# First stage: TensorE's order inside a slot of the state scan

## The diff under test

Only the order in which TensorE issues its work in a slot changes; no instruction is added or removed. In slots 9 to 15 the experts' step goes ahead of `add_up`; in slot 8 it stays behind. `dt_project` (dt's projection, which waits for ScalarE's copy of the projection) goes from behind `add_up` in slot 7 to ahead of `add_up` in slot 8. `choice_turn` in slot 7 goes from ahead of `add_up` to behind it.

```diff
                     project(i + 1) if n == 7 and prep else None
-                    choice_turn(i - 1) if n == 7 and post else None
+                    dt_project(i + 1, 1 - par) if n == 8 and prep else None
+                    if post and n > 8:
+                        experts(i - 1, n - 8, not prep)
                     if n:
                         add_up(i, n - 1)
                     elif post:
                         add_up(i - 1, NST - 1)
+                    choice_turn(i - 1) if n == 7 and post else None
                     if tail and n < 2:
                         experts(i - 2, 8 + n)
                     if prep:
                         x_half(i + 1) if n == 2 else None
                         convolve(i + 1) if n == 3 else None
                         z_half(i + 1) if n == 4 else None
-                        dt_project(i + 1, 1 - par) if n == 7 else None
                     gate_logits(i - 1) if n == 5 and post else None
-                    if post and n >= 8:
-                        experts(i - 1, n - 8, not prep)
+                    if post and n == 8:
+                        experts(i - 1, 0, not prep)
```

## What the kernel has to compute

```python
# mixer: D_INNER = 256, 16 states
xz = x_bf @ in_proj_w.T ; x_in, z = split(xz)
x_conv = silu(causal_depthwise_conv(x_in))
proj = x_conv @ x_proj_w.T                    # dt_raw | B | C
delta = softplus(dt_raw @ dt_proj_w.T + dt_proj_b)
h = exp(delta * A) * h + (delta * u) * B      # scan over the tokens, 16 states
y = sum over states of h * C
out = ((y + x_conv * D_skip) * silu(z)) @ out_proj_w.T
# experts, on layernorm(x + out): the one expert with the largest logit
logits = xf @ Wg + bg ; idx = argmax(softmax(logits))
h = gelu(xf @ W1[e] + b1[e]) ; y = h @ W2[e] + b2[e]
```

## Baseline

| what | value |
| --- | --- |
| time, median of 3 runs | 3816.54 us |
| profiled execution, its own time | 3813.07 us |
| its span | 3811.3 us |
| mean granted clock of TensorE | 0.952 |
| PE busy | 3323.9 us (87%) |
| DVE busy | 2706.4 us (71%) |
| POOL busy | 2780.0 us (73%) |
| ACT busy | 2209.2 us (58%) |

### Its profile

One profiled execution on the slowest core, in us unless ns is written; L12 is line 12 of the kernel. 1 busy time (PEld: TensorE's weight loads), 2 busy tenths in 40 slices (PEclk: granted clock), 3 DMA queues, 4 the chain that ended last, 5 costly groups with the idle time before them and its releaser, 6 DMA issues. The chain is left out here.

```text
span 3811.3 us, 68315 instructions
## 1 busy us (share of the span) xinstructions
PE 3323.9 (87%) x25505; PEld 2335.0 (61%) x25505; DVE 2706.4 (71%) x4099; ACT 2209.2 (58%) x4247; POOL 2780.0 (73%) x1790
## 2 busy tenths in 40 slices
PE   3788888888887999999999999999999999557786
PEld 1344444444444687778878877777877877435553
DVE  4888888888895666766677667766676666784541
ACT  5788888888873455555555555555555555114443
POOL 3777777777773788887888788878887888006886
PEclk9999999999998999999999999999999999887887
DMA  3000000001000000000000000000000000103444
GB/s 125 28 28 33 28 28 33 28 28 33 28 29 7 11 7 4 4 7 7 7 2 7 7 7 2 7 7 7 2 7 7 7 4 4 37 6 68 85 83 71
DMA packets 75448, 88.60 MB, mean 23 GB/s; under 512 B 17696, under 2 KB 56224, under 8 KB 75040
## 3 DMA queue, kind: packets, MB, share of 16 engines
q1 hardware_dynamic: 56736, 69.82, 6.0%
q0 software_dynamic: 18432, 14.95, 2.7%
HBM read 68.23 MB, written 16.52 MB: 22 GB/s over the span
## 5 line engine op out<-in xcount | busy, mean ns | idle before, releaser
L1041 POOL TENSOR_SCALAR b_probs<-b_probs,b_inv 128x512 f32<-128x512 f32 x1024 | 1583.2, 1564 | 366.5 <-DVE b_inv L1198 364.7
L1077 ACT ACTIVATE b_probs<-b_s_ps,b_neg_max 128x512 f32<-128x512 f32 x1024 | 694.4, 693 | 648.6 <-DVE b_neg_max L1193 648.6
L341 POOL TENSOR_TENSOR choice_place<-a_h,a_c_row 128x1024 f32<-128x1024 f32 x256 | 544.6, 2132 | 222.0 <-DVE a_h L686 216.7
L1193 DVE TENSOR_REDUCE b_neg_max<-b_s_ps 128x2 f32<-128x1024 f32 x512 | 601.9, 1216 | 68.2 <-PE b_s_ps L1355 68.1
L781 PE MATMUL a_y_ps<-choice_place,a_ident_f 128*128 128x512 f32 x1024 | 530.5, 643 | 101.0 <-POOL choice_place L341 80.6
L686 DVE TENSOR_TENSOR_SCAN a_h<-key_home,a_drive 128x1024 f32<-128x1024 f32 x256 | 584.3, 2283 | 25.3
L1367 PE MATMUL b_pt_ps<-attention_ident,b_probs 128*128 128x128 f32 x4096 | 558.7, 279 | 12.7 <-POOL b_probs L1041 10.6
L1367 PEld LDWEIGHTS b_pt_ps<-attention_ident,b_probs 128*128 128x128 f32 x4096 | 438.5, 141 | 146.0 <-issue 97.7
L1355 PE MATMUL b_s_ps<-b_k_t,b_q_t 64*128 64x256 f32 x4096 | 513.7, 390 | 1.9 <-ACT b_probs L1077 1.9
L1379 PEld LDWEIGHTS b_o_ps<-b_probs_t,b_v 128*64 128x64 f32 x8192 | 441.9, 137 | 114.9 <-ACT b_probs_t L1084 72.8
L1379 PE MATMUL b_o_ps<-b_probs_t,b_v 128*64 128x128 f32 x8192 | 503.8, 276 | 0.0
(11 more groups left out here) (230 smaller groups left out, 4744.7 us busy)
## 6 DMA issues: line engine op xcount, KB each, us to landing
a_c_row<-a_c_rows SPq DMA_DIRECT2D x64, 512.0 KB, 3.8
c_w<-in_e_w SPq DMA_DIRECT2D x48, 256.0 KB, 2.7
out<-x_all SPq DMA_DIRECT2D x16, 256.0 KB, 2.3
token_rows<-b_xl SPq DMA_DIRECT2D x16, 256.0 KB, 2.3
c_w<-in_e_w SPq DMA_DIRECT2D x48, 64.0 KB, 2.8
token_rows<-x_all SPq DMA_DIRECT2D x1, 1536.0 KB, 11.5
c_xg<-token_rows,c_slot_token POOLq DMA_INDIRECT x96, 2.8
out<-c_yw,c_slot_token POOLq DMA_INDIRECT x96
```

Of the source, the lines that this page charges most:

```text
L341: pool.tensor_tensor(hc[:, n % 2, :, :], h[:, n % 4, :, :], c_row[:, n, :].unsqueeze(1).to_broadcast([P, 2, SEQ]), ALU.mult).then_inc(hc_m ...
L1041: pool.tensor_scalar(probs[:, g % 4, h, :], probs[:, g % 4, h, :], inv[:, g % 4, h:h + 1], None, ALU.mult).then_inc(evened, 1)
L1077: ins = act.activation(probs[:, g % 4, h, :], s_ps[:, g % 2, h, :], ACT.Exp, bias=neg_max[:, g % 2, h:h + 1], accum_out=sums[:, g % 2, h:h ...
L1193: dve.tensor_reduce(neg_max[:, g % 2, :], s_ps[:, g % 2, :, :], AX.X, ALU.max, negate=True).then_inc(maxed, 1)
```

## Timing with the edit

Slower: a run takes 1.9% more time than it did.

The changed kernel takes 3888.97 us (median of 4 runs, 3880.67 to 3894.87) against 3817.3 us before in the same comparison: a ratio of 1.0187, with a 95% interval of 1.0167 to 1.0207. It is about 72 us slower. The profiled execution took 3894.02 us with a span of 3892.2 us, and the mean granted clock of TensorE is 0.936 (0.952 before).

The account below looks back on a forecast made before the run. VectorE's drives and scans were taken to set the pace, stalled by TensorE's late spreading of B's row behind ScalarE's gelu. Terms: 27 (later drive) + 11 (clock) - 6 (recovered) = 32 us, giving 3848 us, range 3822 to 3872 us.

Parts of the forecast that it names:

- VectorE sets the pace and ScalarE's gelu is an anchor: First stage: VectorE's drives and scans set the pace; ScalarE works gapless up to slot 10's first gelu, unmoved by TensorE's order.
- The sum falls behind the gelu and the drive of state 12 comes 1.9 us later, 27 us in all: Slot 10: state sum (1.88 us), formerly free during the gelu wait, follows the expert's step; 14 x 1.9 = 27 us.
- A longer wait costs clock, half of 1.65 us a sequence, 11 us in all: Slot 10: sum matmuls took 3.53 instead of 1.88 us after 2.65 us idling; about half counted, 14 x 0.8 = 11 us.
- 0.4 us a sequence come back at other waits: Waits elsewhere in each sequence: some 0.4 us a sequence should be recovered, 6 us in all.
- The later dt projection's gain is lost at the gelu, and the later turning is free: Slots 8 and 9: dt's 2.18 us wait moves away, state 10's drive starts earlier, gain lost at gelu; later turning free.
- Slot 10 is the place: TensorE's wait for slot 10's first gelu grows from 1.57 to about 3.4 us, paid once in each of sequences 1 to 14.

## Looking back

### Why the prediction foresaw slower, but not by how much

The main cause: in slots in which an expert's step (its products down and up) waits for a gelu of ScalarE, the change takes away the work that TensorE did during that wait, the four matmuls of the state sum, and puts it behind the wait, ahead of the spreading of B's row that VectorE's next drive needs. Of the 72 us this reordering itself is about 20 us, and the slow clock that TensorE got in and after its longer waits is about 50 us. That is read from three ratios, each to the kernel before on the same chip: 1.0187 for the change, 1.0111 with TensorE kept busy by useless matmuls in slot 10's wait (29 us less), 1.0052 with slots 1 and 2 filled as well (22 us less), which leaves 20 us, 13 to 26 by its interval.

- *VectorE sets the pace and ScalarE's gelu is an anchor.* Right. From ScalarE's copy of the turned norm in slot 5 to the first gelu in slot 10 are 24.02 to 24.03 us in nearly every one of sequences 1 to 14 of all eight kernels, whatever TensorE's order is.
- *The sum falls behind the gelu and the drive of state 12 comes 1.9 us later, 27 us in all.* Right in mechanism and near in size. With the waits filled, the way from the gelu to that drive was 4.94 us instead of 3.22 us, 1.7 us more, and the kernel was about 20 us slower, with an interval that nearly reaches 27 us.
- *A longer wait costs clock, half of 1.65 us a sequence, 11 us in all.* This is the step that failed: the term was mis-sized four to five times, about 50 us instead of 11. The prediction halved a loss that the trace of before showed nearly in full in ten of 14 sequences (3.37 to 3.65 us for the four matmuls behind a wait of some 2.65 us; 1.98 us in three others), and it counted the sum alone, though the step between the wait and the sum slows as well: in one sequence of the changed kernel down took 2.08 instead of 1.16 us, up 1.91 and 0.63 instead of 1.02 and 0.38 us, the sum 2.85 instead of 1.88 us, at a granted clock of 0.54 to 0.61. From the gelu to the drive were up to 7.94 us; over sequences 1 to 14 this way is 31 us longer than with slot 10's wait filled, which agrees with the 29 us of the ratios. And it looked for the loss in slot 10 only: in 12 of the 14 sequences the clock fell in slot 2 too (before in one), where the sum then took 2.99 to 3.68 us instead of 1.98 us and VectorE stood still in slot 4.
- *0.4 us a sequence come back at other waits.* No: the adding of the mixture waits about 0.7 us less in slot 2, and the norm statistics in slot 4 wait about as much longer. With all these waits filled, the way from the drive of state 12 to slot 5's copy in the next sequence is as long as before, 44.3 against 44.4 us in the median.
- *The later dt projection's gain is lost at the gelu, and the later turning is free.* Right: these two moves alone measured 0.9999 (0.9989 to 1.0008).
- *Slot 10 is the place.* Only half right. With slot 10 alone changed the kernel took 3860.92 us, but with slot 10 alone put back it still took 3854.0 us, since the same wait opened in slot 12 at the next pair of gelus. With both put back it took 3827.77 us, 1.0022 of before.

The granted clock of 0.54 is near the lower of TensorE's two levels, 1.2 of 2.4 GHz. The Trainium skill says in "TensorE: Matmul & The Clock Gate" (Part 1) that a gate halves the clock when the engine has lately been little used. The trace agrees: the two stretches of 4 us with a clock of 0.61 and 0.54 lie at and behind a wait of 4.11 us, and with that wait filled the clock was 1.00 and the same matmuls took their full-speed times.

The stall in slot 4 comes from the clock in slot 2, as filling shows; why the clock falls there in most sequences and not in all was not tried and stays open.

### What to carry to other kernels

Work that stands in front of a wait in an in-order queue is free as long as the wait is longer than the work; before moving a waiting instruction forward, find who ends its wait, and if that engine is saturated, count what the move uncovers: here 1.88 us of matmuls that cost nothing ahead of the wait cost 1.7 us a sequence behind it. For TensorE an uncovered wait can count more than once: the wait, and all matmuls between it and the next consumer at the lower clock. When one such place is mended, look at the next place that waits for the same engine. Useful work is the better filling: with useless matmuls in the waits the kernel took 3841.38 us, with the sum put back into the waits of slots 10 and 12 it took 3827.77 us.

### What was not expected of the hardware

- Useless matmuls made the kernel faster: 16 a sequence took 28 us off the changed kernel (3888.97 to 3860.85 us), and with 10 more in slots 1 and 2 the time was 3841.38 us.
- The clock fell at shorter waits than 4 us too: with slot 10 alone put back, down took 2.08 and 1.87 us behind 2.39 and 2.47 us of waiting; with slots 10 and 12 put back it took 1.16 us behind 1.76 us. But the length of the one wait does not settle it. With dt's projection and the turning moved alone, down took 1.16 us in one sequence and 2.08 us in another behind the same 2.40 us; in the changed kernel it took 1.16 us in two sequences and 2.07 and 2.08 us in two others behind the same 3.50 us; and the sum of slot 2 took 1.98 us in one sequence and 3.07 us in another behind the same 1.23 us.
